# A new order for the head-pair loop of an attention layer, with one evacuation shared by two engines

## The edit

TensorE's list: the logits of step 2 move from behind to ahead of the two q projections. At the end of a pair the first logits of the next pair move ahead of `pv(3)`, and the last quarter of the convolution moves behind it. `pv(2)` and `comp_out(1)` change places. ScalarE and VectorE: of the two banks of turned probabilities in steps 2 and 3, ScalarE now copies one and VectorE the other; in steps 0 and 1 ScalarE still copies both. VectorE takes `scores` of windows 4 and 5 ahead of the softmax of the compressed branch, and ScalarE's list is put in an order to match.

```diff
--- before.py
+++ after.py
@@ -565,15 +565,15 @@
                         last.then_inc(pt_done, 1)
 
                 def pv(step):
-                    if step == 0:
-                        pe.wait_ge(o_evac, p * 2 + FREE_BANK)
+                    if step % 2 == 0:
+                        pe.wait_ge(o_evac, p * 2 + (step // 2 + FREE_BANK))
                     pe.wait_ge(pt_evac, p * T + (2 * step + 2 + FREE_BANK))
                     for b in (2 * step, 2 * step + 1):
                         for c in range(0 if b else 1, 2):
                             for h in range(2):
                                 last = pe.matmul(p_o[64 * h:64 * h + 64, (b % 4) * P:(b % 4 + 1) * P].rearrange("p (s n) -> p s n", s=2),
                                                  v_tok[s][:, b - 1 + c, 64 * h:64 * h + 64], prob_T[:, :, c, b % 2, h],
-                                                 start=(b == 0), stop=True, skip_group_check=True)
+                                                 start=(b == 0 or (b == 4 and c == 0)), stop=True, skip_group_check=True)
                         last.then_inc(pv_done, 1)
 
                 def comp_turn():
@@ -589,14 +589,11 @@
                                 last.then_inc(filled[sub], 1)
 
                 def comp_out(half):
-                    if half == 0:
-                        for b in range(2):
-                            pe.wait_ge(emptied[b], pr.ordinal(f"c{b}", PAIR_ITEMS if prep else LAST_ITEMS))
-                    else:
-                        pe.wait_ge(o_evac, p * 2 + (1 + FREE_BANK))
+                    for b in range(2):
+                        pe.wait_ge(emptied[b], pr.ordinal(f"c{b}", PAIR_ITEMS if prep else LAST_ITEMS))
                     pe.matmul(p_o[:].rearrange("p (b s n) -> p b s n", b=4, s=2), cv_bd[:],
                               pc_T[:].rearrange("p (s b n) -> p b s n", s=2, b=T)[:, 4 * half:4 * half + 4],
-                              start=(half == 1), stop=(half == 0), skip_group_check=True).then_inc(comp_done, 1)
+                              start=False, stop=True, skip_group_check=True).then_inc(comp_done, 1)
 
                 def y(j):
                     half = j // 2
@@ -637,11 +634,10 @@
                     item("v0", project(2, 0))
                     item("v1", project(2, 1))
                 turn_probs(0)
+                sims(p, s, 2)
                 if prep:
                     item("q0", project(0, 0))
                     item("q1", project(0, 1))
-                sims(p, s, 2)
-                if prep:
                     pe.wait_ge(bd2_ready, p * 8 + 12)
                     pe.wait_ge(conv_in[nx], (pr.nxt_use + 1) * 64)
                     pe.wait_ge(csim_read, p + 1)
@@ -661,16 +657,16 @@
                 turn_probs(2)
                 if prep:
                     conv(nx, 32, 48)
+                pv(2)
                 comp_out(1)
-                pv(2)
                 y(0)
                 y(1)
                 turn_probs(3)
                 if prep:
+                    sims(p + 1, nx, 0)
+                pv(3)
+                if prep:
                     conv(nx, 48, CBS).then_inc(conv_done, 1)
-                pv(3)
-                if prep:
-                    sims(p + 1, nx, 0)
                 y(2)
                 y(3)
 
@@ -791,7 +787,7 @@
                     act.wait_ge(pt_done, p * T + (2 * step + 2 + FREE_PT))
                     act.wait_ge(pv_done, p * T + (2 * step + FREE_PV))
                     lo = 0 if step else 128
-                    for sub in range(2):
+                    for sub in range(1 if step > 1 else 2):
                         act.copy(turned_o[:, 0, sub, lo:], p_pt[sub][:, lo:]).then_inc(pt_evac, 1)
 
                 def built(n):
@@ -822,17 +818,19 @@
                 if prep:
                     built(3)
                     evac("v0")
+                turned(0)
+                if prep:
                     second_half("v1")
-                turned(0)
-                if prep:
-                    evac("q0")
                 act.wait_ge(cs_ready, p + 1)
                 act.activation(c_e[:], c_s[:], ACT.Exp).then_inc(ce_ready, 1)
                 if prep:
+                    evac("q0")
+                exps(p, 4)
+                if prep:
                     second_half("q1")
+                exps(p, 5)
+                if prep:
                     evac("t0")
-                exps(p, 4)
-                exps(p, 5)
                 turned(1)
                 evac("c0")
                 exps(p, 6)
@@ -998,7 +996,7 @@
 
             dve.wait_ge(gates, 2)
 
-            CCHAIN, LCHAIN = 8, 5
+            CCHAIN, LCHAIN = 8, 4
 
             def scores(p, b):
 
@@ -1051,6 +1049,11 @@
                     dve.wait_ge(pv_done, p * T + (4 * half + 4 + FREE_PV))
                     dve.tensor_copy(o_T[:, half], p_o[:]).then_inc(o_evac, 1)
 
+                def turned(step):
+                    dve.wait_ge(pt_done, p * T + (2 * step + 2 + FREE_PT))
+                    dve.wait_ge(pv_done, p * T + (2 * step + FREE_PV))
+                    dve.tensor_copy(turned_o[:, 0, 1], p_pt[1][:]).then_inc(pt_evac, 1)
+
                 dve.wait_ge(sel_done, p + 1)
                 for h in range(2):
                     dve.tensor_copy(ck_bd[64 * h:64 * h + 64, 16 * h:16 * h + 16], ck_ps[64 * h:64 * h + 64, 16 * h:16 * h + 16])
@@ -1074,6 +1077,8 @@
                 link_c(dve.tensor_reduce(c_m[:], cs2, AX.X, ALU.max))
                 dve.tensor_tensor(out=cs2, in0=cs2, in1=c_m[:].unsqueeze(2).broadcast_to([P, 2 * T, NB]), op=ALU.subtract).then_inc(cs_ready, 1)
                 row_scale(2, 2)
+                scores(p, 4)
+                scores(p, 5)
                 dve.wait_ge(ce_ready, p + 1)
                 ce2 = c_e[:].rearrange("p b h n -> p (b h) n")
                 link_c(dve.tensor_reduce(c_l[:], ce2, AX.X, ALU.add))
@@ -1083,25 +1088,24 @@
                                          in1=c_g[:].unsqueeze(2).broadcast_to([P, 2 * T, NB]), op=ALU.mult))
                 link_c(dve.tensor_copy(c_p[:, :, 0:3:2], c_f[:].unsqueeze(2).broadcast_to([P, T, 2, 2 * NB])))
                 dve.tensor_tensor(out=c_p[:, :, 1], in0=c_f[:], in1=c_p[:, :, 0], op=ALU.subtract).then_inc(pc_ready, 1)
-                scores(p, 4)
                 if prep:
                     evac("t1")
-                scores(p, 5)
-                row_scale(4)
-                row_scale(5)
+                row_scale(4, 2)
+                scores(p, 6)
                 evac("c1")
-                scores(p, 6)
                 scores(p, 7)
                 o_out(0)
+                turned(2)
                 row_scale(6, 2)
                 y_add(0)
                 y_add(1)
-                if prep:
+                turned(3)
+                if prep:
+                    scores(p + 1, 0)
+                o_out(1)
+                if prep:
+                    scores(p + 1, 1)
                     conv_out(p + 1, pr.nxt, pr.nxt_use)
-                o_out(1)
-                if prep:
-                    scores(p + 1, 0)
-                    scores(p + 1, 1)
                 y_add(2)
                 y_add(3)
                 assert c[0] == CCHAIN and l[0] == LCHAIN, (c, l)
```

More of the change, by code:

```diff
@@ L669, in pair @@
                 if prep:
-                    conv(nx, 48, CBS).then_inc(conv_done, 1)
+                    sims(p + 1, nx, 0)
                 pv(3)
                 if prep:
-                    sims(p + 1, nx, 0)
+                    conv(nx, 48, CBS).then_inc(conv_done, 1)
                 y(2)
@@ L824, in pair @@
                     evac("v0")
-                    second_half("v1")
                 turned(0)
                 if prep:
-                    evac("q0")
+                    second_half("v1")
                 act.wait_ge(cs_ready, p + 1)
@@ L1098, in pair @@
                 y_add(1)
+                turned(3)
                 if prep:
-                    conv_out(p + 1, pr.nxt, pr.nxt_use)
+                    scores(p + 1, 0)
                 o_out(1)
                 if prep:
-                    scores(p + 1, 0)
                     scores(p + 1, 1)
+                    conv_out(p + 1, pr.nxt, pr.nxt_use)
                 y_add(2)
```

## The computation

```python
q, k, v = split(rms_norm(x) @ w_qkv)
# compressed branch: every 64 tokens of k (and of v) become one
ck = einsum('bhnti,hoit->bhno', k_blocks + k_pos, kc_w) + kc_b
cv = einsum('bhnti,hoit->bhno', v_blocks + v_pos, vc_w) + vc_b
comp  = softmax(masked(q @ ck.T * SCALE)) @ cv      # with 4 memory tokens
# local branch: windows of 128 tokens, each sees itself and the window before
local = softmax(masked(q @ [k_prev, k_cur].T * SCALE)) @ [v_prev, v_cur]
out = ((cw[..., 0:1] + cw[..., 1:2]) * local + cw[..., 2:3] * comp) @ w_out
x = x + out + ffn(x)
```

## Baseline

| | before |
|---|---|
| median time | 581.7 us (581.46 to 582.97) |
| profiled execution, its time and its span | 580.68 us, 579.0 us |
| TensorE matmul busy | 531.0 us (92%) |
| VectorE busy | 395.4 us (68%) |
| ScalarE busy | 296.9 us (51%) |
| GpSimd busy | 175.8 us (30%) |
| chain that ended last, by engine | PE 40%, DVE 39%, issue 11%, ACT 8% |
| mean granted TensorE clock | 0.982 |

### Profiler output for the unedited kernel

How to read it: one execution, slowest core, us unless ns; L and a number is a source line. 1 busy time by engine, 2 the same in 40 slices (tenths; PEclk the granted TensorE clock), 3 DMA queues, 4 the chain that set the end, 5 groups by cost and what they waited for, 6 DMA issues and landing times.

```text
span 579.0 us, 21264 instructions
## 1 busy us (share of the span) xinstructions
PE 531.0 (92%) x8966; PEld 403.7 (70%) x8966; DVE 395.4 (68%) x1258; ACT 296.9 (51%) x860; POOL 175.8 (30%) x236
## 2 busy tenths in 40 slices
PE   4687998899999999999999999999999999999965
PEld 4475885767677777777677767676777777776744
DVE  6866757485767767585858585868576675858563
ACT  1527636545464727274654555554646373636452
POOL 6691002415050414222232324140505142322131
PEclk9699999999999999999999999999999999999979
DMA  7900019361524435260708080716243342600002
GB/s 293 354 31 1 2 27 424 162 267 65 218 115 160 173 108 222 69 264 16 316 3 329 4 326 6 283 50 233 99 186 147 137 195 80 252 12 2 3 2 74
DMA packets 19679, 82.65 MB, mean 143 GB/s; under 512 B 4736, under 2 KB 8960, under 8 KB 11008
## 3 DMA queue, kind: packets, MB, share of 16 engines
q1 hardware_dynamic: 19584, 81.29, 35.9%
HBM read 80.24 MB, written 1.05 MB: 140 GB/s over the span
## 4 chain that ended last, share of the span: by engine, by line
PE 40%; DVE 39%; issue 11%; ACT 8%; DMA 1%; SPq 0%; DVEq 0%; ACTq 0%
DVE kvb L912 13%; PE bank L607 11%; PE bank L574 9%; PE bank L457 6%; DVE s_neg L1010 5%; ACT turned_o L795 4%; PE bank L564 4%; PE bank L542 3%; PE bank L597 2%; DVE acc L1047 2%; DVE turned_o L1052 2%; PE bank L586 2%; PE bank L439 1%; DVE c_p L1084 1%; DVE c_f L1082 1%
## 5 line engine op out<-in xcount | busy, mean ns | idle before, releaser
L392 POOL TENSOR_TENSOR prob_pad<-prob_pad,rloc 128x384 f32<-128x384 f32 (+1 forms) x128 | 100.4, 800 | 324.3 <-DVE rloc L1041 324.2
L779 ACT ACTIVATE prob_pad<-s_neg,ncol 128x192 f32<-128x192 f32 (+1 forms) x256 | 111.9, 438 | 52.7 <-DVE ncol L1010 51.2
L795 ACT COPY turned_o<-bank 128x512 f32<-128x512 f32 (+1 forms) x128 | 65.0, 560 | 65.0 <-PE bank L564 64.9
L439 PE MATMUL bank<-xr_h,pw_h 128*128 128x512 f32 x192 | 82.3, 429 | 9.9 <-ACT v_T L701 4.5
L912 DVE TENSOR_TENSOR kvb<-bank,pos_T 64x512 f32<-64x512 f32 x124 | 85.2, 687 | 3.7 <-PE bank L439 0.5
L1047 DVE TENSOR_TENSOR acc<-acc,bank 128x512 f32<-128x512 f32 x64 | 44.0, 688 | 56.0 <-PE bank L607 55.8
L1010 DVE CUSTOM_DVE_ANT_0 s_neg<-bank,mask_l 128x192 f32<-128x192 f32 (+1 forms) x256 | 75.0, 344 | 5.1 <-PE bank L542 1.6
L439 PE MATMUL bank<-xr_l,pw_h 128*128 128x512 f32 x192 | 75.9, 395 | 0.0
L439 PE MATMUL bank<-xr_h,pw_l 128*128 128x512 f32 x192 | 75.6, 394 | 0.0
L457 PE MATMUL bank<-conv_w,kvb 128*32 128x64 f32 x4096 | 70.7, 221 | 1.3 <-issue 1.3
L607 PE MATMUL bank<-out_w,turned_o 128*128 128x256 f32 x256 | 63.8, 392 | 3.2 <-DVE turned_o L1052 3.2
(11 more groups left out here) (156 smaller groups left out, 772.4 us busy)
## 6 DMA issues: line engine op xcount, KB each, us to landing
conv_w<-in_conv_dram SPq DMA_DIRECT2D x64, 1024.0 KB, 9.3
proj_w<-in_proj_dram SPq DMA_DIRECT2D x16, 384.0 KB, 3.7
raw<-in_w_dram SPq DMA_DIRECT2D x2, 1024.0 KB, 10.8
out_w<-in_L_attn_w_out_dram SPq DMA_DIRECT2D x16, 128.0 KB, 2.1
acc<-in_L_attn_inp_dram SPq DMA_DIRECT2D x4, 256.0 KB, 3.5
pos_T<-in_pos_dram SPq DMA_DIRECT2D x1, 1024.0 KB, 7.7
out_dram<-acc SPq DMA_DIRECT2D x4, 256.0 KB, 2.2
conv_b<-in_bias_dram SPq DMA_DIRECT2D x16, 16.0 KB, 12.1
```

Of the source, the lines that this page charges most:

```text
L392: pool.tensor_tensor(out=prob[:, b % 4, :, lo:KW], in0=prob[:, b % 4, :, lo:KW], in1=rloc[:, b].unsqueeze(2).broadcast_to([P, 2, KW - lo]) ...
L439: last = pe.matmul(ps[:], w[:, kt, j, :], x[:, kt, half * 512:half * 512 + 512], start=(n == 0), stop=(n == len(parts) - 1))
L779: act.activation(prob[:, b % 4, h, lo:KW], s_neg[:, b % 2, h, lo:KW], ACT.Exp, bias=ncol[:, b, h:h + 1], scale=-1.0, accum_out=lsum[:, b, ...
L795: act.copy(turned_o[:, 0, sub, lo:], p_pt[sub][:, lo:]).then_inc(pt_evac, 1)
```

## Expected

TensorE was taken as nearly always at work, so only its remaining waits could be won: 0.6 + 0.2 - 0.1 = 0.7 us, times 15 pairs, 10.5 us off 581.7. Predicted 571.0 us, 8 chances in 10 for 566.5 to 578.5.

## On the chip

Run time went down by 3.5%.

| | before | after |
|---|---|---|
| median time of 5 runs | 582.8 us (581.5 to 583.4) | 561.25 us (560.5 to 564.35) |
| ratio | 1 | 0.9645, 95% interval 0.9618 to 0.9672 |
| span of the profiled execution | 579.0 us | 562.6 us |
| chain that ended last, by engine | PE 40%, DVE 39% | PE 81%, DVE 10% |

The account below looks back on a forecast made before the run.

Parts of the forecast that it names:

- the waits of the first half: TensorE's waits around the q projections and before the logits of step 3 go: about 0.6 us a pair.
- the end of the pair: A convolution quarter behind the last product with V covers VectorE's copy: 0.2 us a pair, perhaps 0.1 us lost.
- the 13.7 us of listed waits: TensorE's waits in all: logits for row minima 6.0 us, projections for v copy 4.5, output product for bank copy 3.2.
- The price that the forecast named: The compressed softmax comes some 0.2 us later, which nothing awaits for another 2 us.
- the wait at q: The q projection waits 0.27 us for ScalarE's v copy; step 2 logits put ahead cover this and about 0.1 us more.
- the wait for the scores: Step 3 logits wait 0.28 us behind VectorE's compressed softmax; with windows 4 and 5 first, that wait goes.
- The wait of the output product: It waits for VectorE's 0.69 us bank copy; a convolution quarter of about 1 us covers this: 0.2 us a pair.
- The split about pays for the swap: Before the last product with V, copies of 0.56 and 0.69 us side by side offset shorter logits; perhaps 0.1 us lost.
- The strongest way to the other side: VectorE gets 32 more copies, 22 us, and paces the loop: 588 us; chance of slower by over 0.3%: 0.07.
- The copy that the forecast feared behind the output additions: VectorE's last copy of turned probabilities comes late by 0.5 us in each pair, eating all gains.

## Afterwards

### Why the prediction was wrong

The main cause of the measured gain: TensorE's waits for copies and scores in each pair of heads are all but gone, and it now paces the loop nearly without a rest. Its idle time in 14 steady pairs fell from 12.6 to 2.1 us, a pair from 30.64 to 29.35 us, and TensorE's share of the chain that ended last rose from 40% to 81%. The direction and the engine were forecast; the size was not. The forecast was 0.7 us a pair, 10.7 us in all, and 21.5 us came (20.7 by the ratio). Three terms failed, by about 0.2 us a pair each: the waits of the first half, the end of the pair, and an exchange of two products that stood in the sum at nothing. One by one:

- **First half of a pair, forecast 0.6 us, measured 0.83 us.** Which waits go was right, and a kernel with this half alone took 569.4 us (ratio 0.979), 12.4 us less. The term was mis-sized because it took the recorded idle time as the price of a wait. Its parts were 0.27 us ahead of q, about 0.1 us within q and 0.28 us ahead of the logits of step 3, 0.65 us and rounded down. By the starts of the pieces they cost 0.34, 0.13 and 0.35 us. Consecutive matmuls overlap by 0.07 us in the records, so a wait takes that overlap too, and it shows as busy time. For the same reason the 13.7 us of listed waits were no ceiling. The price that the forecast named, a compressed softmax 0.2 us later in the pair, was right and cost nothing: TensorE took its result 1.7 us after it was ready.
- **Why both waits of that half have to go together was missing.** The forecast added the wait at q and the wait for the scores as if each could be won alone, and named only VectorE's order. With TensorE's logits moved and the lists of VectorE and ScalarE left alone, the kernel took 583.8 us (ratio 1.002): no gain. The 0.47 us saved at q came back as a longer wait for VectorE's scores, 0.81 us instead of 0.28. The chain that ended last runs from the last output addition over VectorE, then 2.2 us of ScalarE (the second copy of v, two copies of turned probabilities, the copy of q and the exp of the compressed logits, while VectorE rests for 1.00 us), then VectorE's compressed softmax and the scores to the logits. It lasts 15.86 us before and 15.90 us in that kernel. With VectorE's scores of windows 4 and 5 ahead of the part of the compressed softmax that needs this exp, and ScalarE's list to match, TensorE waits neither at q nor for the scores.
- **End of the pair, forecast 0.2 - 0.1 = 0.1 us, measured 0.28 us.** The wait of the output product was sized well (0.16 us idle, 0.23 us by the starts). "The split about pays for the swap" was the wrong step. The forecast didn't count that the product with V already waited before the change: the convolution quarter ahead of it lasts 1.03 us from start to start, two copies by ScalarE in a row last longer, and the product began 1.24 us after the quarter did, 0.21 us late. Now it begins 0.85 us after the start of the logits, which take 0.77 us and overlap with what follows by 0.07 us: 0.15 us late (0.08 us of it idle). So split and swap together give 0.06 us where 0.1 us of loss was forecast.
- **The exchange of the compressed product and the product with V, forecast nothing, measured 0.19 us.** It wasn't in the sum, and no reason was given for leaving it out. It puts the compressed product, which uses the whole array, beside the output product, which does as well. With this exchange undone in the changed kernel a pair was 0.17 us longer. Done alone on the kernel before it made the kernel slower (ratio 1.006), for the product with V then waited 0.23 us for ScalarE's second copy.
- **The last pair, left out of the sum, gave 1.5 us** (30.2 to 28.7 us). There no convolution fills the time in which TensorE waits for copies; the split of the copies alone took it to 29.3 us at the same clock.
- **The strongest way to the other side, VectorE as the new pace, didn't happen.** Its busy share rose from 68% to 73%, and its share of the last-ending chain fell from 39% to 10%. (The forecast's own 0.5 us a pair would have made it 589 us and not 588.) The copy that the forecast feared behind the output additions starts as soon as ScalarE's does. The timeline of the changed kernel at that place, start us and us first:

```profile
322.71 0.77 PE L542 MATMUL bank<-k_T,q_T 64*64 64x128 f32 x16
322.82 0.59 ACT L791 COPY turned_o<-bank 128x512 f32<-128x512 f32 x1 [4.27 <-PE bank L564]
322.82 0.69 DVE L1055 COPY turned_o<-bank 128x512 f32<-128x512 f32 x1
323.56 1.09 PE L574 MATMUL bank<-turned_o,kqv 128*64 128x128 f32 x16
```

The measured terms add up to 0.83 + 0.28 + 0.19 = 1.30 us a steady pair, and the starts of pairs say 1.29. In the profiled executions the 14 pairs between the first and the last give 17.0 us, since a few pairs of the changed kernel were 0.15 to 0.95 us longer than the steady ones; the first pair gives 0.4 us and the last 1.5 us. That is 18.9 of the 21.5 us. I can't assign the other 2.6 us to a part of the change. The two profiles don't show them: the profiled execution of the changed kernel is the slowest of its five (564.35 us at a mean granted clock of 0.975, while the fastest took 560.46 us at 0.985), its start is 2.1 us longer, and the one of the kernel before (580.68 us) lies below its median.

The part that carries most surprise is the split of the copies. With ScalarE making all the copies again, the changed kernel took 573.3 us (ratio 0.984) instead of 561.25 us (0.9645): 11.5 us. The split alone on the kernel before gave 4.6 us (ratio 0.992). The new orders take away what had stood between the transposes and the products with V (the compressed product at step 2, and 0.3 us of matmuls at step 3), and only two engines copying side by side are quick enough for that. With the new orders and no split the kernel is 3.2 us slower than with the first half of the change alone.

The busy share was a poor guide to what was left. In the 14 pairs TensorE was busy for 97% of the time before, and the stretch still became 4% shorter; 6.6 of the 17.0 us were "busy". The Trainium skill says in "Perfetto Trace Analysis", section "Identifying the Most-Contended Engine", that the matmul busy share isn't a good measure of how close one is to the engine's limit. The trace agrees (416.9 us busy before and 410.4 after, for the same 7589 matmuls).

### What to carry to other kernels

Size a wait from the starts of the pieces around it, against the same two pieces back to back elsewhere, not from the idle time: here each wait cost 0.07 us more than it showed. Before adding up waits on one engine, follow the chain that releases the later one back through the pair, over every engine that it crosses (here VectorE rested 1.00 us in it, for ScalarE); if that chain doesn't pass through the earlier wait, removing the earlier wait only lengthens the later one, and the other lists have to move as well. When work between a producer and its consumer is moved away, the copy that it covered comes onto the path, so shorten the copy (here by sharing it between two engines) in the same step, and test both alone and together.

### What the runs showed of the hardware

The order of differently shaped matmuls has a price of its own. These rows are the matmuls (PE) and weight loads (PEld) of the changed kernel around the output product:

```profile
318.88 1.09 PE L574 MATMUL bank<-turned_o,kqv 128*64 128x128 f32 x16
319.90 0.50 PE L594 MATMUL bank<-pc_T,cv_bd 128*128 128x512 f32 x1
320.01 1.72 PEld L604 LDWEIGHTS bank<-out_w,turned_o 128*128 128x128 f32 x8
320.25 1.89 PE L604 MATMUL bank<-out_w,turned_o 128*128 128x256 f32 x8
322.07 0.71 PE L564 MATMUL bank<-ident,prob_pad 64*128 64x64 f32 x16
```

And these of the kernel before:

```profile
325.10 0.50 PE L597 MATMUL bank<-pc_T,cv_bd 128*128 128x512 f32 x1
325.53 1.09 PE L574 MATMUL bank<-turned_o,kqv 128*64 128x128 f32 x16
326.55 1.59 PEld L607 LDWEIGHTS bank<-out_w,turned_o 128*128 128x128 f32 x8 [0.17 <-issue]
326.55 1.99 PE L607 MATMUL bank<-out_w,turned_o 128*128 128x256 f32 x8
328.48 0.71 PE L564 MATMUL bank<-ident,prob_pad 64*128 64x64 f32 x16
```

Behind the compressed product, whose weights fill the array (128*128) as its own do, the output product's first weights load from 0.11 us into that matmul, and its own first matmul starts 0.24 us after the load does. Behind the product with V, whose weights are 64 columns wide, no weights are loaded ahead: load and first matmul stand at the same start, 1.02 us after the product's. From the start of the first of the three pieces to the next transposes it takes 3.19 us in the new order and 3.38 in the old. Of the 0.19 us, 0.11 lie inside the output product (1.82 us from its start to the transposes, against 1.93). The Trainium skill says in "TensorE: Matmul & The Clock Gate", section "Step-by-step: what each phase is for", that TensorE pulls a weight load ahead of matmuls in flight where the row groups don't conflict or the load goes to the background buffer. The trace agrees for neighbours that use the whole array, and shows no such lead at the change from 64 to 128 columns. That the lead is the whole cause of the 0.19 us is my reading of these rows; no run changed the shape alone.
